# Token transposes of the last three passes as DMA transfers from SBUF to SBUF

## What was changed

For the first pass nothing changes. For the token groups of the other three, the TensorE transposes and the VectorE copies are dropped, and ScalarE issues for each group, once it is normalised, one DMA transfer that transposes 128 tokens x 1024 features from `xn_tm` into `xn_f`. Four semaphores `xd` count their completions; VectorE waits for them before it writes an `xn_tm` buffer again, and TensorE waits for all eight before the first product of the pass.

```diff
--- before.py
+++ after.py
@@ -137,6 +137,8 @@
         cst, lv, mk = sem("cst"), sem("lv"), sem("mk")
 
         xl = [sem("xl%d" % i) for i in range(4)]
+
+        xd = [sem("xd%d" % i) for i in range(4)]
         d_st, d_mv, a_ln, a_rs, d_xn, p_xt, d_xf = (
             sem("d_st"), sem("d_mv"), sem("a_ln"), sem("a_rs"), sem("d_xn"), sem("p_xt"), sem("d_xf"))
 
@@ -316,11 +318,14 @@
 
                 for pair in range(2):
                     for sub in range(2):
-                        if pair == 0:
-                            pe.wait_ge(d_xf, G * p + 4 * (sub + 1))
+                        if pair == 0 and p == 0:
+                            pe.wait_ge(d_xf, 4 * (sub + 1))
+                        if pair == 0 and sub == 0 and p:
+                            for k in range(4):
+                                pe.wait_ge(xd[k], 32 * p)
                         for w in range(2):
                             i = base + 2 * pair + w
-                            if n == 4:
+                            if n == 4 and p == 0:
                                 for k in range(4, G):
                                     x_transposes(k)
                             pe.wait_ge(*unit_in(i))
@@ -380,8 +385,6 @@
                     for sub in range(2):
                         group(n, i, 0, Ar, sub, p_w3)
                         n += 1
-                        if p + 1 < NP and 1 <= 2 * oc + sub <= G:
-                            x_transposes(G * (p + 1) + 2 * oc + sub - 1)
 
         @block.vector
         def _(v):
@@ -401,16 +404,16 @@
                 s = n % 2
                 v.wait_ge(a_rs, n + 1)
                 if n >= 4:
-                    v.wait_ge(p_xt, n - 3)
+                    v.wait_ge(p_xt, min(n - 3, G))
+                if n >= G + 4:
+                    v.wait_ge(xd[n % 4], 16 * ((n - G) // 4))
                 v.tensor_scalar(out=xn_tm(n), in0=xt(n), scalar1=mv[:, s, 0:1],
                                 scalar2=rstd[:, s, 0:1], op0=ALU.subtract,
                                 op1=ALU.mult).then_inc(d_xn, 1)
 
             def xn_copy(n):
-                p, g = divmod(n, G)
+                g = n
                 v.wait_ge(p_xt, n + 1)
-                if p:
-                    v.wait_ge(p_u2, 64 * p)
                 v.tensor_copy(out=xn_f[:, :, g * P:(g + 1) * P],
                               in_=PSB[:, :].rearrange("p (c t) -> p c t", c=CH)).then_inc(d_xf, 1)
 
@@ -518,12 +521,9 @@
                     v.scalar_tensor_tensor(out=res(r), in0=PSF[:, r % 4, :],
                                            scalar=vec["w3s"][:, oc:oc + 1], in1=res(r),
                                            op0=ALU.mult, op1=ALU.add).then_inc(d_w3, 1)
-                    if p + 1 < NP and r <= G:
-                        if r:
-                            xn_copy(G * (p + 1) + r - 1)
-                        if r < G:
-                            layer_norm(G * (p + 1) + r)
-                            normalise(G * (p + 1) + r)
+                    if p + 1 < NP and r < G:
+                        layer_norm(G * (p + 1) + r)
+                        normalise(G * (p + 1) + r)
 
         @block.scalar
         def _(s):
@@ -603,9 +603,12 @@
                     for g in range(G):
                         n = G * (p + 1) + g
                         rstd_of(n)
+                        s.wait_ge(d_xn, n + 1)
                         if g < 4:
-                            s.wait_ge(d_xn, n + 1)
                             load_x(n + 4)
+                        s.wait_ge(p_u2, 64 * (p + 1))
+                        s.dma_start_transpose(out=xn_f[:, :, g * P:(g + 1) * P],
+                                              in_=xn_tm(n)).then_inc(xd[n % 4], 16)
                 for oc in range(CH):
                     s.wait_ge(d_w3, 16 * p + 2 * (oc + 1))
                     s.dma_start(out=out_d[oc * P:(oc + 1) * P, p * T:(p + 1) * T],
```

## The computation

```python
xn = _layernorm(x, axis=-1)                     # x: (16, 2048, 1024), float32
x = x + attn(xn) + ffn(xn)
...
# attn: softmax over the 16 entries of the first axis, 16 heads of 64
qkv = xn @ Wqkv.T + bqkv                        # 1024 -> 3072
attn = softmax(mask + scale * einsum('bnd,bmd->bnm', q, k))
out = einsum('bnm,bmd->bnd', attn, v) @ Wproj.T + bproj
# ffn
h = silu(tlin(xn, w1_w, w1_s)) * tlin(xn, w2_w, w2_s)   # 1024 -> 4096
h = gelu(tlin(h, h1_w, h1_s)); h = gelu(tlin(h, h2_w, h2_s))   # 4096 -> 4096, twice
ffn = tlin(h, w3_w, w3_s)                           # 4096 -> 1024
```

## Where the time went without the edit

| | |
|---|---|
| median of 3 runs | 5438.63 us (5437.69 to 6408.28) |
| the profiled execution's own time | 5436.38 us |
| its span, slowest core | 5434.4 us (all cores 5421.3 to 5434.4) |
| TensorE matmul busy | 5382.5 us, 99% |
| VectorE, ScalarE, GpSimd busy | 821.9, 1089.6 and 60.8 us |
| DMA | 557.75 MB, 103 GB/s mean |

### Profiler output for the unedited kernel

How to read it: one execution, slowest core, us unless ns; L and a number is a source line. 1 busy time by engine, 2 the same in 40 slices (tenths; PEclk the granted TensorE clock), 3 DMA queues, 4 the chain that set the end, 5 groups by cost and what they waited for, 6 DMA issues and landing times.

```text
span 5434.4 us, 61790 instructions; the slowest of 8 cores (5421.3 to 5434.4 us)
## 1 busy us (share of the span) xinstructions
PE 5382.5 (99%) x25856; PEld 2446.8 (45%) x25856; DVE 821.9 (15%) x1056; ACT 1089.6 (20%) x2156; POOL 60.8 (1%) x121
## 2 busy tenths in 40 slices
PE   7999999999999999999999999999999999999999
PEld 3444444444444444444444444444444444444444
DVE  4530000003352000000335200000034520000001
ACT  1741011010174110110027300100102721101100
POOL 1000000000000000000000000000000000000000
PEclk9999999999999999999999999999999999999999
DMA  7566666668221222222422222222242122222222
GB/s 175 136 156 154 155 148 154 152 152 216 92 78 70 78 78 78 77 72 77 152 81 78 78 78 78 73 75 78 78 155 86 63 86 76 73 77 78 78 85 102
DMA packets 83694, 557.75 MB, mean 103 GB/s; under 512 B 9616, under 2 KB 9696, under 8 KB 21984
## 3 DMA queue, kind: packets, MB, share of 16 engines
q1 hardware_dynamic: 56448, 406.87, 21.0%
q0 software_dynamic: 14304, 100.79, 11.3%
q10 hardware_dynamic: 12672, 46.14, 2.4%
HBM read 536.96 MB, written 117.44 MB: 120 GB/s over the span
## 4 chain that ended last, share of the span: by engine, by line
PE 98%; DMA 1%; DVE 0%; issue 0%; ACTq 0%; DVEq 0%; ACT 0%; SPq 0%
PE PSF L264 95%; PE PSF L340 2%; DMA Br<-xf 1%; PE PSF L306 0%; DMA Br<-x 0%; PE PSF L291 0%; PE PSB L276 0%; DVE Br L511 0%; DVE stats L393 0%; ACTq L598 0%; DVE stats L394 0%; DVE xn_f L414 0%; DVE Br L405 0%; DVE QA L487 0%; DVE Br L518 0%
## 5 line engine op out<-in xcount | busy, mean ns | idle before, releaser
L264 PE MATMUL PSF<-Ar,wbuf 128*128 128x512 bf16 x10240 | 2215.4, 379 | 0.0
L264 PE MATMUL PSF<-Br,wbuf 128*128 128x512 bf16 x8192 | 1768.8, 379 | 0.0
L264 PEld LDWEIGHTS PSF<-Ar,wbuf 128*128 128x128 bf16 x10240 | 1001.0, 98 | 1202.5
L264 PEld LDWEIGHTS PSF<-Br,wbuf 128*128 128x128 bf16 x8192 | 801.6, 98 | 966.5
L264 PE MATMUL PSF<-xn_f,wbuf 128*128 128x512 bf16 x5120 | 1121.2, 380 | 4.1 <-DVE xn_f L414 2.5
L264 PEld LDWEIGHTS PSF<-xn_f,wbuf 128*128 128x128 bf16 x5120 | 496.2, 98 | 601.9 <-issue 9.3
L511 DVE SCALAR_TENSOR_TENSOR Br<-PSF,v_bproj,Br 128x512 f32<-128x512 f32 x64 | 46.3, 748 | 3620.0 <-DMA Br<-xf 2693.0
L593 ACT ACTIVATE Ar<-PSF,v_h2s 128x512 bf16<-128x512 f32 x256 | 176.5, 690 | 1591.6 <-PE PSF L264 1591.6
L587 ACT ACTIVATE Br<-PSF,v_h1s 128x512 bf16<-128x512 f32 x256 | 176.5, 689 | 1561.2 <-PE PSF L264 1561.2
L461 DVE SCALAR_TENSOR_TENSOR Ar<-PSF,v_w2s,Br 128x512 bf16<-128x512 f32 x256 | 191.3, 750 | 381.8 <-PE PSF L264 360.4
L578 ACT ACTIVATE Br<-Br,nmax 128x128 f32<-128x128 f32 x512 | 200.1, 392 | 1.3
(11 more groups left out here) (44 smaller groups left out, 663.5 us busy)
## 6 DMA issues: line engine op xcount, KB each, us to landing
wbuf<-h_bf SPq DMA_DIRECT2D x192, 1024.0 KB, 4.9
wbuf<-w_bf SPq DMA_DIRECT2D x72, 1024.0 KB, 5.0
wbuf<-h POOLq DMA_DIRECT2D x64, 1024.0 KB, 9.9
h_bf<-wbuf SPq DMA_DIRECT2D x64, 1024.0 KB, 3.9
wbuf<-w POOLq DMA_DIRECT2D x24, 1024.0 KB, 12.2
w_bf<-wbuf SPq DMA_DIRECT2D x24, 1024.0 KB, 7.2
wbuf<-wqkv_bf SPq DMA_DIRECT2D x18, 1024.0 KB, 6.0
Br<-xf ACTq DMA_DIRECT2D x32, 512.0 KB, 12.6
```

The source lines that it names most:

```text
L264: mm = pe.matmul(out=PSF[:, n % 4, :], lhsT=weights(i, kc, jj), rhs=rhs[:, kc, sub * N:(sub + 1) * N], start=(kc == 0), stop=(kc == nk - 1))
```

## Forecast, written ahead of the run

TensorE was taken as the bound, with 98% of the span in the chain of waits; 24 x 0.45 = 10.8 us saved and no exposed wait gave 5438.6 - 10.8 = 5427.8 us, predicted as 5428 us, range 5423 to 5475.

## On the chip

Change in run time: +0.73%.

With the change the kernel is slower by 0.73%: the ratio of its time to that before is 1.0073, 95% interval [1.0059, 1.0087]. Executions in which one die or both ran at a lower clock are left out of every kernel time in this document, since both kernels have them; what remains here is 5475.01, 5477.19 and 5481.60 us against 5437.69, 5438.63 and 5440.18 us.

The account below looks back on a forecast made before the run.

Parts of the forecast that it names:

- Removing 24 groups of TensorE transposes gives 10.8 us: Last product of a pass: 24 transpose groups of about 0.45 us each leave TensorE, the critical engine, saving 10.8 us.
- The copy out of PSUM is worth nothing: Last product of a pass: dropping the copy out of PSUM gains nothing, as VectorE has no share in the chain.
- A transposing transfer costs half of a 512 KB load, 6.6 us, so the eight keep pace: ScalarE queue: each 256 KB transfer takes 6.6 us, half the 13.1 us of a 512 KB load, keeping pace with rounds.
- The issue must not hold ScalarE, so no wait is exposed: ScalarE, between deviations: 6.76 us idle per round, then PSUM buffers for 20 us, absorb the issue; no exposed wait.
- The rival: Transposing transfers at 26 us each run one after another: 110 us exposed per pass, 5758 us; slower by over 2%: 0.16.

## Afterwards

### Why the prediction was wrong

**Removing 24 groups of TensorE transposes gives 10.8 us: right.** In the later passes a round of 32 matmuls with its transposes went from 7.35 to 6.90 us without them. The fastest core took 5411.4 us against 5421.3 us before, and with all eight transposes of a pass issued after ScalarE's last reciprocal deviation the kernel took 5427.9 us, 10.7 us under 5438.6 us.

**The copy out of PSUM is worth nothing: right.** VectorE did not bound the stage.

**A transposing transfer costs half of a 512 KB load, 6.6 us, so the eight keep pace: right in two stages, wrong in the third.** Measured are 4.2 us (median) in the stages of the second and third pass, and 24.4 us, up to 75.1 us, in the first pass on the slowest core. The price was taken as one number for three stages. The page of the kernel before showed that they differ: the DMA is 5 to 6 tenths busy through most of the first pass and 2 through most of the others, and only in the first does GpSimd load and cast weights while SyncE stores them. I read the steady stage of the second pass and multiplied it by three.

**The issue must not hold ScalarE, so no wait is exposed: this is the step that failed.** The condition was the right one, but it was taken as met without a price for the issue. The cover counted on was 6.76 us of ScalarE's idle time in a round and 20 us of PSUM buffers. In the later passes the issue takes 1.23 us. In the first pass of the slowest core the issue of one load took 27.50 us and that of the transpose behind it 41.45 us, 68.95 us in a row, and TensorE's exposed waits came to 54.6 us instead of none. The forecast also had no term for what the transposes do to the transfers beside them: a casting weight load that took 12.9 us to land before took 72.9 us.

**The rival, eight transfers of 26 us each that end 110 us after the next pass should start, in each of three passes, 5758 us: not what happened.** The median of 24.4 us to landing comes near its price, but in one pass only and not on all cores, and the time was lost in another way: no product waited for a transposed group at the start of a pass. The loss went through ScalarE's held issue, by 18.0 to 54.6 us of TensorE's waiting on six of eight cores.

The main cause of the slower time is this: in the first pass, transposing transfers meet the casting weight loads and the bfloat16 stores, and on six of the eight cores profiled the DMA throughput collapses (on the slowest to 75, 131 and 41 GB/s in three stretches of 20 us, against 219 GB/s before). ScalarE is held in its DMA issues, VectorE waits 67.80 us for a deviation, and TensorE stands 45.44 us at one point and 54.6 us in all. With the transposes of that one stage back on TensorE the kernel took 5429.5 to 5432.4 us; with GpSimd's casting loads of w3 cut to 1/64 it took 5422.9 us in one execution, and with SyncE's stores of w3 cut to 1/64 5426.0 to 5428.8 us; with plain copies of the same shape in place of the transposes 5428.3 and 5429.8 us.

Three things stay open. One is how much of the loss a free ScalarE alone would win back: the casting load that landed at 1383.3 us on the slowest core holds the weights of a round that would have begun at about 1351 us, so by this estimate some 32 us of the wait would have remained. Another is what inside the DMA makes the transposes so costly beside the two streams; a nearly full DMA alone does not, since plain copies kept 234 GB/s at a share of 0.97. The third is why the same mix does no harm on some cores: over three executions 12 of the 24 core spans, 5411.4 to 5427.7 us, show no loss, and they are not always the same cores.

The Trainium skill (Advanced Engine Details and Errata, section "X-Bar Transpose (TRN2)") says that transposing DMAs are as fast as regular ones. The traces agree where the DMA has room: 4.2 us to landing against 4.2 us for plain copies of the same shape. They do not agree in the loaded stage: up to 75.1 us against 15.8 us on the same core. The measurement decides.

### What to carry to other kernels

A transfer's price belongs to the stage in which it runs: before moving work to the DMA, read the DMA share of every stage that gets it, and be most careful where several queues already work at once, as here at a share of 0.85 to 0.91. Do not put a transfer that may be held between two small operations that another engine waits for. Here the kernel that issued its transposes after the last of these operations kept the whole gain, though that edit also moved them past most of the weight loads, and which of the two won it is not shown. And compare the cores and several executions: where the same program costs 5411 us on one core and 5475 us on another at the same work, and the cores change places between executions, look for contention before a dearer instruction.

### What the runs showed of the hardware

- The DMA's rate fell with transposes in the mix, not with packets as such: 41 GB/s in a 20 us stretch at a share of 1.86, against 234 GB/s at 0.97 with plain copies of the same pieces. It did not fall on every core: another one moved 252 GB/s at 1.06 with the same transposes.
- An issue on ScalarE is not always short: 1.23 us for this transpose and 0.60 us for the plain copy by the medians of the later passes, and 41.45 us for one that began when transposes issued 38 and 44 us earlier had not yet landed. The computing instructions behind it wait too: the next one came 70.26 us after the one before.
- The granted clock of TensorE fell with its idleness: 0.56 and then 0.50 of full speed while it stood from 1340 to 1380 us, which is the lower of its two levels, 1.2 GHz. The 32 matmuls after that took 9.09 us, where 32 took 7.07 us in the kernel before.
